# Matmuls of ones at the start, value biases folded by VectorE, Wv's low half on VectorE, and a new call order, in a cross-attention and FFN kernel

## The chip, the cores and the metric

The kernel runs on the eight cores of one Trainium2 chip. Each core takes 4 of the 32 batches and all weights, and no core talks to another. The metric is the device time of the slowest core in microseconds. The five engines are TensorE (PE; its weight loads are PEld), VectorE (DVE), ScalarE (ACT), GpSimd (POOL) and SyncE (SP), which issues most transfers.

## What is computed

For each batch there are 100 tokens of 512 features (x) and 361 context rows of 256 features, the last 16 of which are the "dca" rows.

```python
xn  = layernorm(x)
q   = ln_head(xn @ Wq + bq)                   # 16 heads of 32
k,v = ln_head(y_main @ Wk + bk), y_main @ Wv + bv
kd,vd = ln_head(y_dca @ Wkd + bkd), y_dca @ Wvd + bvd
ctx = softmax(q k^T * SCALE) v + softmax(q kd^T * SCALE) vd
x1  = x + ctx @ Wo + bo
t   = layernorm(x1)
h   = silu(bitlinear(t, w1)) * bitlinear(t, w2)
out = x1 + bitlinear(h, w3)                   # ternary weights, activations rounded to 8 bits
```

The rows of a softmax sum to one, so the value biases add (bv + bvd) @ Wo to every token. The kernel adds this row to bo instead of adding bv and bvd to the values.

## The kernel before, in words

Each batch b passes through these stages. K and V come from three row tiles (128, 128 and 89 rows), Q from one of 100 rows. An fp32 product in the projections is written as three products of a high and a low part (`high_*` on ScalarE or VectorE rounds to the high part, `low_*` subtracts it from the full value). `bias_k`, `square_k`, `var_k`, `k_norm` (POOL's power) and `norm_k` normalise K's heads, then `turn_k` transposes on TensorE and `affine_k` copies back with the weights of the norm; Q does the same. `scores(b, g, i)` makes the scores of two heads, `row_max` (VectorE) takes their maxima and copies the dca columns out, `softmax` (ScalarE) takes exp with the maximum as bias and accumulates the row sums in `rsum`. `turn_p`/`copy_pt` transpose the probabilities, and `context` multiplies them by V. `dca_shift`, `softmax_dca`, `dca_scale`, `turn_d`, `copy_d` and `context_d` do the same for the dca part.

The sum of a row is divided out at the end. `spread_r(b)` (L1738) inverts the 16 sums of each token, and copies each result 32 times into RE, 100x512. `turn_r` transposes RE, `copy_r` copies it to CF, and `norm_ctx` multiplies. `project_o`, `add_x`, the `t_*` calls and the FFN follow: `gate`, `lift`, `swish`, `gate_up`, `hidden`, the `z_*` calls, `turn_h`, `down`, `finish`. The FFN weights come in twelve pieces, each loaded by SyncE into one of four places, summed (`sum_piece`) and rounded (`round_piece`) on ScalarE, and clipped on VectorE (`ternary_piece`).

TensorE waits for eight constants that POOL makes, then transposes and spreads K's bias, and starts K's projection (`project_k`, the waits inside it in `project_y`). Q's projection (L568) waits for `low_x` on VectorE and for both pieces of Wq's low part; `pe.wait_ge(k_biased, 3)` stands ahead of it. `fold_bias` on TensorE (L550) multiplies bvs = bv + bvd, broadcast, by the four chunks of Wo; `fold_bias` on VectorE (L1629) adds bo. POOL's queue begins with low_y(0), x_norm(0), clear_vb (a fill of VB with zeros, L394), and the low parts of the second half of Wq and of all of Wv (L409).

Each engine runs its own hand-written list of calls in order, with semaphores between the lists. The last argument of a call is its bank of PSUM (0 to 7), and a bare `pe.wait_ge` ahead of a TensorE call waits until the bank it takes is free again. SyncE's list interleaves loads with `place_dca_v(u)`, four small transfers each that put the dca values into VB.

## Time and profile before

| | |
|---|---|
| median of 3 runs | 193.39 us (191.79 to 193.48) |
| profiled execution, its own time | 192.65 us |
| its span on the slowest core (core 3) | 190.8 us |
| spans of the other cores | 186.8 to 190.1 us |
| busy, core 3 | PE 173.6, DVE 160.6, ACT 155.6, POOL 78.0 us |
| chain that ended last | PE 55%, DVE 20%, ACT 10%, issue 7%, DMA 4% |

The busy times belong to one core. The chain is followed back from the last instruction to what released it at each step. All times in the rows are microseconds from the start of the span of core 3, unless marked ns. "Idle before" in square brackets is how long the engine waited ahead of an instruction, and for whom.

### The profile page before, as it was taken

How to read it: one execution, taken by the hardware profiler on the slowest of the kernel's cores; microseconds unless marked ns; L12 is line 12 of the kernel's file. 1: busy time of each engine (PE TensorE's matmuls, PEld its weight loads, DVE VectorE, ACT ScalarE, POOL GpSimd, SP SyncE). 2: the span in 40 equal slices, each digit the busy share in tenths (PEclk: the TensorE clock that was granted, in tenths of full speed). 3: DMA queues.
4: the chain of work that ended last, by engine and by line, in shares of the span. 5: the costliest groups of instructions: out<-in, count | busy, mean ns of one | idle time of the engine just before them, and what ended most of it. 6: DMA issues, size and time to landing. Idle time of an engine off the chain costs nothing.

```text
span 190.8 us, 3848 instructions; the slowest of 8 cores (186.8 to 190.8 us)
## 1 busy us (share of the span) xinstructions
PE 173.6 (91%) x1338; PEld 119.3 (63%) x1338; DVE 160.6 (84%) x350; ACT 155.6 (82%) x342; POOL 78.0 (41%) x56
## 2 busy tenths in 40 slices
PE   0689699999999999599999999999999999999991
PEld 0548466676766467467775776776565777676650
DVE  0789979999998999975888967979799899999951
ACT  3324647999999997678999999999999999976970
POOL 4084548499599659006199106400501003011110
PEclk9999879999999999958999999999999999999998
DMA  5999998400205146400000005742000000001022
GB/s 125 230 312 258 333 261 306 169 5 2 81 3 156 19 144 170 141 3 2 2 3 0 0 8 146 210 135 116 5 2 0 3 0 3 0 0 43 0 63 71
DMA packets 8388, 16.84 MB, mean 88 GB/s; under 512 B 2758, under 2 KB 3782, under 8 KB 8368
## 3 DMA queue, kind: packets, MB, share of 16 engines
q1 hardware_dynamic: 8364, 16.58, 29.2%
q8 instruction: 11, 0.18, 0.4%
q14 instruction: 9, 0.07, 0.1%
q10 hardware_dynamic: 4, 0.00, 0.0%
HBM read 15.63 MB, written 0.82 MB: 86 GB/s over the span
## 4 chain that ended last, share of the span: by engine, by line
PE 55%; DVE 20%; ACT 10%; issue 7%; DMA 4%; SPq 0%; POOL 0%; DVEq 0%; ACTq 0%
PE Z L504 17%; PE Z L638 8%; PE Z L631 7%; ACT Pb L1238 5%; PE Z L649 4%; DMA XC<-x 4%; PE Z L686 4%; PE Z L576 4%; DVE WS L1847 3%; ACT W L1120 2%; DVE SG L1832 2%; DVE zmax L1853 2%; PE Z L602 2%; DVE nmax L1719 2%; PE Z L667 1%
## 5 line engine op out<-in xcount | busy, mean ns | idle before, releaser
L1238 ACT ACTIVATE Pb<-Z,nmax 100x345 f32<-100x345 f32 x64 | 34.8, 557 | 3.3 <-DVE nmax L1719 3.0
L402 POOL TENSOR_TENSOR kr<-kvar,half 128x16 f32<-128x16 f32 (+1 forms) x9 | 26.3, 2930 | 17.6 <-DVE kvar L1703 17.5
L1719 DVE TENSOR_REDUCE nmax<-Z 100x2 f32<-100x690 f32 x32 | 27.7, 866 | 0.0
L638 PE MATMUL Z<-ident,Pb 100*128 100x100 f32 (+1 forms) x192 | 23.5, 257 | 0.6 <-ACT Pb L1238 0.5
L638 PEld LDWEIGHTS Z<-ident,Pb 100*128 100x128 f32 (+1 forms) x192 | 19.0, 148 | 7.7 <-issue 3.8
L1252 ACT ACTIVATE PTs<-Z 128x400 f32<-128x400 f32 (+1 forms) x48 | 22.5, 510 | 0.5 <-PE Z L638 0.2
L399 POOL TENSOR_TENSOR CNlow<-CF,CNhigh 128x400 fp32r<-128x400 f32 x4 | 4.1, 1034 | 43.8 <-DVE CNhigh L1773 43.8
L686 PE MATMUL Z<-W,XQT 128*100 128x512 fp8e4 (+1 forms) x96 | 21.5, 362 | 0.1
L631 PE MATMUL Z<-KT,QT 32*100 32x361 f32 x128 | 18.3, 523 | 0.4 <-ACT Pb L1238 0.2
L1120 ACT ACTIVATE W<-RAW,wscale 128x1408 int8<-128x1408 f32 x12 | 17.5, 1475 | 0.2 <-DVE wscale L1758 0.2
L1112 ACT ACTIVATE W<-RAW 128x1408 fp8e4<-128x1408 f32 x12 | 16.6, 1388 | 0.0
L686 PEld LDWEIGHTS Z<-W,XQT 128*100 128x100 bf16 x96 | 11.3, 125 | 5.7 <-issue 0.4
L1238 ACT ACTIVATION_READ_ACCUMULATOR Pb<-Z,nmax 100x1 f32 x64 | 13.7, 213 | 0.0
L1718 DVE COPY SD<-Z 100x32 f32<-100x32 f32 x32 | 6.0, 186 | 7.7 <-PE Z L631 7.4
L649 PE MATMUL Z<-PTs,V 128*32 128x100 f32 (+1 forms) x384 | 12.1, 261 | 0.0
L1195 ACT ACTIVATE Ksq<-Kb 128x512 f32<-128x512 f32 (+1 forms) x12 | 7.6, 632 | 5.1 <-DVE Kb L1694 5.0
L649 PEld LDWEIGHTS Z<-PTs,V 128*32 128x32 f32 (+1 forms) x384 | 8.4, 113 | 4.5 <-ACT PTs L1252 2.3
L710 PE MATMUL Z<-W,HQT 128*100 128x512 fp8e4 x44 | 10.7, 379 | 0.0
L1763 DVE TENSOR_SCALAR W<-W 128x1408 fp8e4<-128x1408 int8 x12 | 10.5, 881 | 0.0
L402 POOL TENSOR_TENSOR qr<-qvar,half 100x16 f32<-100x16 f32 x3 | 9.4, 3118 | 2.2 <-DVE qvar L1680 2.2
L1215 ACT ACTIVATE KT<-Z,norm 128x512 f32<-128x512 f32 (+1 forms) x12 | 8.8, 742 | 1.3 <-PE Z L602 1.2
L1709 DVE TENSOR_TENSOR Kb<-Kb,kr 128x512 f32<-128x512 f32 (+1 forms) x12 | 9.6, 801 | 0.0
(197 smaller groups left out, 457.9 us busy)
## 6 DMA issues: line engine op xcount, KB each, us to landing
RAW<-w1r SPq DMA_DIRECT2D x4, 704.0 KB, 15.9
RAW<-w2r SPq DMA_DIRECT2D x4, 704.0 KB, 4.5
RAW<-w3r SPq DMA_DIRECT2D x4, 704.0 KB, 4.5
Yf<-yT SPq DMA_DIRECT2D x4, 361.0 KB, 7.7
wqf<-wq SPq DMA_DIRECT2D x2, 512.0 KB, 9.5
wof<-wo SPq DMA_DIRECT2D x1, 1024.0 KB, 12.1
XC<-x SPq DMA_DIRECT2D x4, 200.0 KB
out<-OUT SPq DMA_DIRECT2D x4, 200.0 KB
```

The source lines that it names most:

```text
L402: pool.tensor_tensor(dst, src, half[0:rows, 0:n], ALU.pow).then_inc(ready, 1)
L504: mm = pe.matmul(out_, l, r, start=n == 0, stop=n == len(terms) - 1)
L631: mm = pe.matmul(S[k + j][0:S1, 0:S2], QT[b % 2][r, g, :], KT[b % KTS][r, g, :], start=True, stop=True)
L638: mm = pe.transpose(S[k][0:ROWS[c], j * S1:j * S1 + S1], Pb[0:S1, g % 2, j, c * P:c * P + ROWS[c]], ident[0:S1, 0:S1])
L649: mm = pe.matmul(S[k][HD * j:HD * j + HD, g * S1:g * S1 + S1], V[b % 2][0:K, c, HD * h:HD * h + HD], PTs[CH * (g % 2) + c][0:K, j * S1:j * ...
L686: mm = pe.matmul(S[k][0:S1, 0:NCOL[n]], XQT[t % 2][:, c * S1:c * S1 + S1], W12[w][:, c * HID + NOFF[n]:c * HID + NOFF[n] + NCOL[n]], start ...
L710: mm = pe.matmul(S[k][0:S1, :], HQT[:, i * S1:i * S1 + S1], W3[:, i * QD:i * QD + QD], start=i == 0, stop=i == HC - 1)
L1112: act.activation(ternary_place(q), raw_place(q), ACT.Abs, accum_out=wabs[:, q:q + 1], saturate=False).then_inc(f_abs, 1)
L1120: act.activation(rounded_place(q), raw_place(q), ACT.Copy, scale=wscale[:, n:n + 1]).then_inc(f_rounded, 1)
L1238: act.activation(Pb[0:S1, g % 2, j, :], S[k][0:S1, 0:MAIN], ACT.Exp, bias=nmax[b % 2][:, h:h + 1], accum_out=rsum[b % 2][:, h:h + 1]).then ...
L1252: act.activation(PTs[CH * (g % 2) + c][0:ROWS[c], :], S[k][0:ROWS[c], 0:GROUP * S1], ACT.Copy).then_inc(pt_copied, 1)
L1719: dve.tensor_reduce(nmax[b % 2][:, h:h + 2], Z[0:S1, k:k + 2, 0:MAIN], X, ALU.max, negate=True).then_inc(s_max, 1)
```

## The change

- POOL fills `ones` with its first instruction, and TensorE waits for that alone before eight matmuls of ones by ones (128 columns) into bank 7. Four more follow the spread of K's bias.
- POOL fills VB before low_y(0), and makes no low half of Wv; VectorE does, after the variance of K's second tile.
- The product of the value biases with Wo is made on VectorE: `fold_bv(c)` scales chunk c of wof by bvs and adds the chunk before. One matmul of ones then sums the 128 rows.
- `spread_r` becomes `invert_sums`: one reciprocal over 100x512 elements, which reads each sum 32 times.
- ScalarE waits ahead of each batch's first softmax for the inversion and the scaling two batches back.
- The lists of all engines have a new order, and PSUM banks are given anew.

```diff
@@ gpsimd
+            pool.memset(ones[:, :], 1.0).then_inc(ones_set, 1)
             pool.memset(one[:, :], 1.0).then_inc(one_set, 1)
...
-            pool.memset(ones[:, :], 1.0).then_inc(const_ready, 1)
...
+            clear_vb()
             low_y(0)
             x_norm(0)
-            clear_vb()
             low_w(Wq, wqf, slice(2, 4), wq_high, 2, q_ready2)
-            low_w(Wv, wvf, slice(0, KC), wv_high, 1, v_ready)
             low_y(1)
...
             low_y(2)
+            low_w(Wo, wof, slice(2, 4), wo_high, 1, o_ready)
+            q_norm(1)
...
             k_norm(3, 0)
+            residual(0)
+            residual(1)
+            residual(2)
             low_ctx(0)
@@ sync
             place_dca_v(0)
+            place_dca_v(1)
             load_y(3)
-            place_dca_v(1)
+            place_dca_v(2)
             load_piece(4)
-            place_dca_v(2)
             place_dca_v(3)
             place_dca_v(4)
-            load_piece(5)
             place_dca_v(5)
             place_dca_v(6)
+            place_dca_v(7)
+            load_piece(5)
             load_piece(6)
-            place_dca_v(7)
@@ tensor
+            def warm_up(k, n):
+                for _ in range(n):
+                    pe.matmul(S[k][:, 0:P], ones[:, :], ones[:, :], start=True, stop=True)
...
             def fold_bias(k):
-                pe.wait_ge(bvs_ready, 1)
-                pe.wait_ge(wo_loaded, 16)
-                for c in range(QC):
-                    mm = pe.matmul(S[k][:, :], bvs[:, c:c + 1].to_broadcast([P, P]), wof[:, c, :], start=c == 0, stop=c == QC - 1)
-                mm.then_inc(bo_done, 1)
+                pe.wait_ge(bv_folded, QC)
+                pe.matmul(S[k][:, :], ones[:, :], wof[:, QC - 1, :], start=True, stop=True).then_inc(bo_done, 1)
...
+            pe.wait_ge(ones_set, 1)
+            warm_up(7, 8)
+            pe.wait_ge(const_ready, 7)
+            turn_bias(1)
+            spread_bias(3)
+            warm_up(7, 4)
             project_k(0, 0, 6)
             project_k(0, 1, 7)
+            pe.wait_ge(k_biased, 1)
+            turn_x(0, 6)
+            project_k(0, 2, 5)
+            project_dca_k(2)
+            pe.wait_ge(b_copied, 1)
+            project_q(0, 1)
+            project_v(0, 0, 0)
...
+            scores(1, 1, 1, 6)
             context(0, 3, 0)
             pe.wait_ge(pt_copied, 12)
+            fold_bias(3)
+            pe.wait_ge(p_exp, 20)
+            project_k(3, 0, 4)
+            turn_p(1, 0, 0, 5)
+            pe.wait_ge(p_exp, 22)
+            turn_p(1, 0, 1, 1)
+            turn_x(3, 2)
+            pe.wait_ge(bo_ready, 1)
+            project_v(2, 0, 3)
+            pe.wait_ge(p_exp, 24)
+            turn_r(0, 6)
@@ scalar, softmax
+                if h == 0:
+                    need(act, r_recip, b - 1)
+                    need(act, d_ready, b - 1)
@@ vector
-            def spread_r(b):
+            def invert_sums(b):
                 need(dve, rt_done, b)
                 dve.wait_ge(p_exp, H * (b + 1))
                 if b == 0:
+                    dve.wait_ge(bo_done, 1)
+                dve.reciprocal(heads(RE[:, :]), spread(rsum[b % 2][:, :], HD)).then_inc(r_recip, 1)
+
+            def fold_bv(c):
+
+                if c == 0:
+                    dve.wait_ge(bvs_ready, 1)
                     dve.wait_ge(o_ready, 2)
-                    dve.wait_ge(bo_done, 1)
-                then(dve.reciprocal(rrec[b % 2][:, :], rsum[b % 2][:, :]))
-                dve.tensor_copy(heads(RE[:, :]), spread(rrec[b % 2][:, :], HD)).then_inc(r_spread, 1)
+                    dve.tensor_scalar(wof[:, 0, :], wof[:, 0, :], bvs[:, 0:1], None, ALU.mult).then_inc(bv_folded, 1)
+                else:
+                    dve.wait_ge(bv_folded, c)
+                    dve.scalar_tensor_tensor(out=wof[:, c, :], in0=wof[:, c, :], scalar=bvs[:, c:c + 1], in1=wof[:, c - 1, :],
+                                             op0=ALU.mult, op1=ALU.add).then_inc(bv_folded, 1)
...
+            low_w(Wk, wkf, slice(1, 2), wk_high, 2, k_ready)
             stats_x(0)
-            low_w(Wk, wkf, slice(1, 2), wk_high, 2, k_ready)
             moments_x(0)
+            bias_k(0, 0, 6)
             norm_x(0)
-            bias_k(0, 0, 6)
             low_w(Wq, wqf, slice(0, 2), wq_high, 1, q_ready)
             var_k(0, 0)
+            low_x(0, 6)
             bias_k(0, 1, 7)
-            low_x(0, 3)
-            bias_k(0, 2, 1)
+            bias_k(0, 2, 5)
             var_k(0, 1)
+            low_w(Wv, wvf, slice(0, KC), wv_high, 1, v_ready)
...
+            row_max(1, 0, 1, 4)
+            row_max(1, 1, 0, 1)
+            invert_sums(0)
+            fold_bias(3)
+            norm_k(2, 1)
+            row_max(1, 1, 1, 6)
...
+            row_max(2, 0, 1, 0)
+            row_max(2, 1, 0, 6)
+            invert_sums(1)
+            row_max(2, 1, 1, 3)
+            dca_scale(1)
...
+            dca_shift(2)
+            invert_sums(2)
+            add_x(1, 7)
+            dca_scale(2)
...
+            invert_sums(3)
+            gate_up(1, 1, 7)
             t_max(2)
+            dca_scale(3)
```

## Rows read from the trace of the kernel before

**Rows 1.** Cores of the chip: span, mean granted TensorE clock.

```profile
core 2: 186.8 us, clock 0.997
core 3: 190.8 us, clock 0.970
```

**Rows 2.** Stretches of core 3: length, busy per engine, clock, DMA share, GB/s.

```profile
60.00:80.00 20.00, 17.79 (x164) 11.62 (x163) 18.45 (x30) 17.02 (x38) 13.05 (x5) 1.00 0.42 125
80.00:136.00 56.00, 55.17 (x541) 38.70 (x543) 45.61 (x110) 53.32 (x138) 19.96 (x11) 0.94 0.17 53
158.00:182.00 24.00, 23.62 (x135) 15.74 (x134) 23.25 (x55) 20.07 (x34) 3.19 (x5) 1.00 0.03 9
```

**Rows 3.** Timeline of the head, VectorE and POOL: start, duration, engine, line, operation.

```profile
12.78 1.81 POOL L395 MEMSET VB<- 128x2048 f32 x1
12.87 2.00 DVE L1652 TENSOR_SCALAR XN<-XC,xmv,xr 100x512 f32<-100x512 f32 x1 [0.67 <-POOL xr L402]
15.38 1.21 DVE L1589 TENSOR_TENSOR Wqlow<-wqf,Wqhigh 128x1024 fp32r<-128x1024 f32 x1
17.22 2.31 DVE L1703 TENSOR_SCALAR kvar<-kvar 128x16 f32<-128x16 f32 x1
21.83 2.40 DVE L1703 TENSOR_SCALAR kvar<-kvar 128x16 f32<-128x16 f32 x1
35.81 0.17 DVE L1703 TENSOR_SCALAR kvar<-kvar 128x16 f32<-128x16 f32 x1
36.50 0.53 DVE L1652 TENSOR_SCALAR XN<-XC,xmv,xr 100x512 f32<-100x512 f32 x1
```

**Rows 4.** TensorE's projections: two rows of the timeline, two of the chain.

```profile
21.26 0.47 PE L576 MATMUL Z<-Wqhigh,XNThigh 128*100 128x512 f32 x1 [1.79 <-DVE Kb L1694]
26.76 0.50 PE L504 MATMUL Z<-Wvhigh,Y0high 128*128 128x512 f32 x1
...
21.26 4.45 PE Z L576 x12
41.39 2.80 PE Z L576 x12
```

**Rows 5.** The stop in the middle: four rows of the timeline, two of the chain.

```profile
74.33 2.39 POOL L399 TENSOR_TENSOR Wolow<-wof,Wohigh 128x1024 fp32r<-128x1024 f32 x1
75.06 2.20 DVE L1673 SCALAR_TENSOR_TENSOR Qb<-mq,Qb 100x512 f32<-100x512 f32 x1
78.18 0.55 ACT L1238 ACTIVATE Pb<-Z,nmax 100x345 f32<-100x345 f32 x1 [2.98 <-DVE nmax L1719]
79.41 0.66 PE L602 MATMUL Z<-ident,Kb 128*128 128x128 f32 x4 [1.80 <-ACT Pb L1238]
...
85.53 2.30 PE Z L504 x6
97.26 1.50 PE Z L504 x6
```

**Rows 6.** Timeline of the bias fold on TensorE, and a three-operand operation of VectorE.

```profile
64.18 3.59 PE L554 MATMUL Z<-wof,bvs 128*128 128x512 f32 x8
...
62.54 0.69 DVE L1673 SCALAR_TENSOR_TENSOR Qb<-mq,Qb 100x512 f32<-100x512 f32 x1
```

**Rows 7.** Groups of VectorE by line: busy us, mean ns, idle before.

```profile
L1744 DVE RECIPROCAL rrec<-rsum 100x16 f32<-100x16 f32 x4 | 1.0, 248 | 0.0
L1612 DVE RECIPROCAL kr<-root 128x48 f32<-128x48 f32 x1 | 0.4, 436 | 0.0
L1745 DVE COPY RE<-rrec 100x512 f32<-100x512 f32 x4 | 1.7, 427 | 0.1
```

**Rows 8.** Timeline: batch 2's first maximum and its first exponential.

```profile
101.52 0.87 DVE L1719 TENSOR_REDUCE nmax<-Z 100x2 f32<-100x690 f32 x1
102.42 0.55 ACT L1238 ACTIVATE Pb<-Z,nmax 100x345 f32<-100x345 f32 x1
```

**Rows 9.** SyncE's last transfers into VB, and their reader on the chain.

```profile
71.66 3.26 SPq L321 DMA_DIRECT2D VB<-VD x4
...
88.18 0.89 PE Z L667 x8
```

More of the change, by code:

```diff
@@ L140, in build @@
         dmax, dsum, drec, drat = (sb(n, [S1, H], F32, early) for n in ("dmax", "dsum", "drec", "drat"))
-        rrec = [sb(f"rrec{i}", [S1, H], F32, early) for i in range(2)]
         KT, V = [None] * KTS, [None, None]
@@ L862, in _ @@
+            turn_q(2, 4)
+            pe.wait_ge(ctx_normed, 1)
+            turn_p(1, 1, 1, 0)
+            pe.wait_ge(pt_copied, 16)
+            turn_k(2, 2, 5)
+            turn_p(1, 1, 2, 3)
+            pe.wait_ge(k_biased, 11)
+            pe.wait_ge(q_biased, 4)
+            scores(1, 3, 0, 6)
+            pe.wait_ge(pt_copied, 17)
+            pe.wait_ge(p_exp, 28)
+            scores(1, 3, 1, 0)
+            project_k(3, 2, 2)
             pe.wait_ge(kt_full, 9)
-            project_v(2, 0, 4)
@@ L954, in _ @@
-            pe.wait_ge(qt_full, 4)
-            pe.wait_ge(pt_copied, 34)
-            scores(3, 0, 1, 3)
+            turn_p(2, 0, 0, 0)
+            pe.wait_ge(p_exp, 38)
+            project_v(2, 2, 6)
+            pe.wait_ge(pt_copied, 25)
+            turn_d(1, 0)
+            turn_p(2, 0, 1, 1)
+            pe.wait_ge(p_exp, 40)
+            scores(2, 2, 0, 3)
+            pe.wait_ge(v_copied, 9)
+            scores(2, 2, 1, 6)
+            pe.wait_ge(d_copied, 2)
+            turn_p(2, 0, 2, 0)
@@ new lines, in _ @@
+            context(1, 3, 5)
+            pe.wait_ge(pt_copied, 26)
+            turn_r(1, 1)
+            context_d(1, 5)
+            pe.wait_ge(x1_ready, 1)
+            turn_p(2, 1, 0, 2)
+            pe.wait_ge(p_exp, 42)
+            project_v(3, 0, 3)
+            pe.wait_ge(pt_copied, 28)
+            turn_p(2, 1, 1, 2)
+            pe.wait_ge(ctx_normed, 2)
+            scores(2, 3, 0, 4)
+            pe.wait_ge(rt_copied, 2)
+            scores(2, 3, 1, 0)
+            pe.wait_ge(v_copied, 10)
@@ L992, in _ @@
[L992 to L996 removed]
+            project_v(3, 2, 5)
+            lift(0, 1, 6)
+            pe.wait_ge(z_done, 1)
+            turn_t(1, 7)
+            turn_p(3, 0, 0, 4)
+            pe.wait_ge(gated, 2)
+            gate(0, 2, 0)
+            pe.wait_ge(ctx_normed, 3)
+            turn_p(3, 0, 1, 1)
+            pe.wait_ge(v_copied, 12)
+            pe.wait_ge(z_done, 2)
@@ new lines, in _ @@
+            softmax(0, 4, 0)
+            softmax(0, 5, 1)
+            affine_k(1, 0, 2)
+            copy_pt(0, 0, 1, 6)
+            square_k(1, 2)
+            round_piece(0)
+            softmax(0, 6, 0)
+            copy_pt(0, 0, 2, 7)
+            softmax(0, 7, 1)
+            softmax(0, 8, 2)
+            softmax(0, 9, 3)
+            affine_q(1, 0)
+            copy_pt(0, 1, 0, 5)
+            copy_pt(0, 1, 1, 3)
+            copy_pt(0, 1, 2, 6)
+            square_k(2, 0)
+            square_q(2)
@@ new lines, in _ @@
+            softmax(1, 11, 2)
+            square_k(3, 1)
+            affine_q(2, 4)
+            copy_pt(1, 1, 1, 0)
+            affine_k(2, 2, 5)
+            sum_piece(6)
+            copy_pt(1, 1, 2, 3)
+            softmax(1, 12, 6)
+            softmax(1, 13, 7)
+            softmax(1, 14, 0)
+            copy_pt(1, 2, 0, 4)
+            softmax(1, 15, 1)
+            copy_pt(1, 2, 1, 2)
+            sum_piece(7)
+            copy_pt(1, 2, 2, 7)
+            copy_pt(1, 3, 0, 6)
+            copy_pt(1, 3, 1, 1)
```

1302 lines of the change are left out of this document (593 added, 709 removed).

## Prediction, made before the changed kernel ran

> **What bounds the kernel now.** I read the spans first. The profiled execution took 192.65 us and its slowest core spans 190.8, so 1.85 us lie around the span, and the median of 193.39 stands 0.74 above it; the fastest core has 186.8 us and a higher mean clock of TensorE [rows 1]. The table by stretches then shows who is full when [rows 2]. In 60 to 80 us VectorE holds 18.45 of 20 us and TensorE only 17.79. In 80 to 136 TensorE holds 55.17 of 56 and ScalarE 53.32, while VectorE has about a fifth of its time free. In 158 to 182 both VectorE and TensorE are full. No engine alone is the bound: the three are coupled, and a stop is cheap only where the next engine has work queued.
>
> The timeline of the head shows VectorE held up. Its normalisation of x takes 2.00 us beside POOL's fill of VB, and 0.53 later; two tiny operations on kvar take 2.31 and 2.40 us, beside POOL's low halves of Wq and Wv, and 0.17 otherwise [rows 3]. TensorE therefore starts Q's projection at 21.26, after 1.79 us idle, and needs 4.45 us for twelve matmuls that take 2.80 later: part of them runs at the lower of its two clock levels [rows 4]. The middle has one large stop: VectorE loses 1.5 us on a multiply at 75.06, beside POOL's low half of Wo. Its next maximum is late, so ScalarE idles 2.98 us ahead of 78.18 and TensorE 1.80 ahead of 79.41, and behind that six projection matmuls take 2.30 us on the chain that take 1.50 later, the lower clock again [rows 5].
>
> **The head.** The VB fill goes first on POOL, when VectorE still waits for its first load; its readers are transfers long behind. Free, and the normalisation gets its 1.4 us back. Wv's low half leaves POOL for VectorE, where the equal one for Wq took 1.21 us [rows 3]; it replaces 2.23 us of being held, 1.0 gained on VectorE and 2.4 on POOL. Two additions of K's bias, 0.6 us each, now stand behind the low half of x that Q's projection needs. So that projection starts 1.4 + 1.2 = 2.6 us earlier. It also stops waiting for them, and with a shorter pause ahead of it the low clock may not come: up to 1.65 more, 4.45 − 2.80. V's projection at 26.76 [rows 4] then moves by about 4.2. The added matmuls of ones stand where TensorE has nothing to do, eight ahead of the first transposes, four in the pause before K's projection; their own cost is 0, and up to 1 if they run over into it. If they raise the clock early, K's first tile still waits for its low half from VectorE, so I add nothing for it. VectorE and TensorE are both full behind the head, which hands the gain on. I take −4.0, bounds −1.0 and −5.0.
>
> **The middle stop.** POOL's second Wo piece stands some fifteen VectorE operations earlier, and batch 1's first maxima stand ahead of a K bias. I take the 2.98 us of ScalarE as gone, and 1.0 of the roughly 2 us that the lower clock cost behind it (0.8 on the six matmuls shown, the rest on the transposes and scores before them), since new pauses may bring it back: −4.0. Bounds: 0, if the Wo piece only holds VectorE elsewhere, and −5.0.
>
> **The bias fold.** TensorE had eight recorded passes in one piece of 3.59 us; one matmul of two passes needs 0.9, so −2.7 there. VectorE gets four operations of 512 columns, at most 0.69 us each: +2.7 [rows 6]. The stretch is tighter on VectorE than on TensorE [rows 2], so I count +1.0, bounds −1.5 and +2.7.
>
> **The inversion.** This part decides. Before, each batch took a reciprocal of 16 sums (0.25) and a copy that widens it to 512 (0.43). After, one reciprocal runs over all 512 elements. It takes 248 ns for 16 and 436 for 48 elements, 5.9 ns for each further one [rows 7]. So 512 need 0.25 + 496 × 0.0059 = 3.2 us, and each batch costs 2.45 more; VectorE's load grows by 9.8 us. No row has 512 elements: the lower bound is the copy's 0.43, the upper this 3.2, and I take 3.2, since two rows fix the slope.
>
> The Trainium skill (VectorE: DVE Perf Modes, First, the fixed hardware budget) says that a reciprocal repeats its divide eight times. The slope of the rows is smaller than eight passes, so the sum goes by the rows and the rule is rival D.
>
> How much of 9.8 reaches the end? Batch 2's first exponential starts at 102.42, when VectorE's maximum for it, begun at 101.52, has just ended: ScalarE has no lead [rows 8]. The new order puts three maxima ahead of batch 1's inversion, and a run of ScalarE copies beside batch 2's. Batch 0's stands between two maxima, ahead of fold_bias on VectorE, and TensorE's project_v(2,0,3) needs that bank back. From the end of the bias matmul, a short inversion with the fold behind it gives the bank back after 1.3 us, one of 3.2 after 3.9; TensorE has a projection (1.5) and three groups of transposes (about 0.35 each) until it asks, 2.5. So it stops for 1.4 at once, and ScalarE's next maximum is late by 2.45. I count 2.4 for batch 0, 2.2 for batch 1, 1.2 for batch 2, and 2.4 for batch 3, whose successors run where VectorE has nothing free: +8.2, bounds +2.4 and +9.8.
>
> **The rest** is reordering. The 32 transfers into VB ended near 75 and their reader came at 88.18 [rows 9]; one more group ahead of a Y load and three ahead of a piece of W shift these by a few us each, inside that cover; should a piece be late, ScalarE's next sum of it stops for the difference. Three residual adds of POOL now stand ahead of low_ctx(0), whose input comes later still. The new waits ahead of a batch's softmax concern inversions two batches back. I count 0.
>
> **The sum:** 192.65 − 4.0 − 4.0 + 1.0 + 8.2 = 193.85, so 193.9 us, 0.3% above the median of before.
>
> **Rivals.**
> A. *The order hides the inversions.* For it: VectorE's free fifth, 10 us in 80 to 136, and filler beside two of them. Against: the zero lead and the bank. Only batch 3's 2.4 is paid: 192.65 − 8 + 1.0 + 2.4 = 188.0.
> B. *The inversions starve ScalarE and TensorE, and the clock falls behind them.* Place: batches 0 and 1. Price: about 2.0 each, as behind 79.41, and the 1.0 taken above: 193.85 + 5.0 = 198.9. It decides from the point where both run dry together as at 78 to 79.4 [rows 5]. For it: it happened so. Against: an idle piece did not lower the clock on every core; core 2's mean is 0.997.
> C. *A reciprocal of a spread input costs no more than the copy.* Nothing in rows 7 speaks for it. 192.65 − 8 + 1.0 − 1.0 = 184.7.
> D. *The divide takes eight passes an element.* One pass is (0.69 − 0.16)/512 = 1.03 ns, with 0.16 as what a reciprocal has left at no elements; 512 then take 4.4 us, 1.2 more a batch: 198.7. The page's rule would give this. Rows 7 contradict it, so its chance is small.
> The change does what it says in each case; only C has it cheaper than it looks.
>
> **The numbers.** A measurement of this kernel tells about 1% from no change: 191.5 to 195.3. My own case has 0.43 and 190.5 to 197 of its own; 0.06 of it is faster, 0.22 the same, 0.15 slower. A has 0.22 and C 0.06, both faster; B 0.22 and D 0.07, both slower. Together: faster 0.34, same 0.22, slower 0.44. Both signs hold much, so the range is wide, 187.0 to 199.5; it leaves out C and the outer parts of A, B and D, some 0.2.
>
> **What would show it.** Q's first projection matmul near 18.7 and no 2.4 us operation on kvar for Wv; ScalarE's long idle piece before batch 1 gone; the bias matmul at 0.9; four reciprocals of 100x512 at 3.2 us, with ScalarE or TensorE idle behind them for a maximum. Reciprocals of 0.5 would be C, of 4.4 D; at 3.2 without new idle time A; a low granted clock in 65 to 110 speaks for B. The prediction fails most easily if the head's 4 us are lost at an engine that is full behind it, or if VectorE's free fifth swallows more than I count.

## The result and the profile after

The changed kernel takes 207.99 us (median of 4 runs, 207.42 to 211.83); the kernel before took 193.09 beside it. The ratio is 1.0765, with a 95% interval of 1.0717 to 1.0812: 14.8 us slower. The forecast was 193.9, no difference, with a range up to 199.5. It was wrong by 14 us.

All differences below are taken from such ratios to the kernel before, times 193.1 us; they leave out runs that the chip disturbed (ten of fourteen in e12, whose median lies 2.3 us above its ratio, elsewhere some tenths), and the pages of e2, e3 and e7 are of such runs. A figure behind ± is the 95% interval.

The cores of the changed kernel, span and mean granted clock of TensorE (they answer to [rows 1]):

```profile
core 2: 198.8 us, clock 0.974
core 4: 206.0 us, clock 0.933
core 5: 196.9 us, clock 0.974
```

The same work ends 9.1 us apart on cores 4 and 5, and the later core has the lower clock. The profile page's first part, and the stretches of core 4 that answer to [rows 2] (busy us of TensorE, its weight loads, VectorE, ScalarE, POOL, then the clock):

```profile
PE 180.5 (88%) x1356; PEld 127.5 (62%) x1356; DVE 174.7 (85%) x351; ACT 156.1 (76%) x342; POOL 75.5 (37%) x55
...
60.00:80.00 20.00, 17.90 (x186) 11.67 (x184) 18.00 (x31) 17.26 (x42) 9.94 (x5) 0.91 0.17 45
80.00:136.00 56.00, 48.11 (x413) 35.26 (x414) 49.92 (x100) 45.47 (x109) 26.77 (x13) 0.92 0.24 77
158.00:182.00 24.00, 21.85 (x204) 16.08 (x201) 20.81 (x43) 17.84 (x38) 1.58 (x2) 0.86 0.01 1
```

In 80 to 136 us TensorE falls from 55.17 busy to 48.11, ScalarE from 53.32 to 45.47, while VectorE rises from 45.61 to 49.92. No engine is full here, while TensorE and ScalarE wait for VectorE, as the rows further down show.

The four inversions by group, and what VectorE does from the first one on (timeline: start, duration, engine, line, operation):

```profile
L1752 DVE RECIPROCAL RE<-rsum 100x512 f32<-100x512 f32 x4 | 13.4, 3344 | 1.6 <-PE Z L554 1.6
...
77.52 3.35 DVE L1752 RECIPROCAL RE<-rsum 100x512 f32<-100x512 f32 x1 [1.60 <-PE Z L554]
80.79 0.63 DVE L1641 TENSOR_TENSOR Bo<-Z,Bo 100x512 f32<-100x512 f32 x1
81.33 0.68 DVE L1718 TENSOR_TENSOR Kb<-Kb,kr 128x512 f32<-128x512 f32 x1
81.93 0.18 DVE L1727 COPY SD<-Z 100x32 f32<-100x32 f32 x1
82.03 0.87 DVE L1728 TENSOR_REDUCE nmax<-Z 100x2 f32<-100x690 f32 x1
```

3.34 us each, 3.2 predicted. Behind each of the four, TensorE stops, and behind the first two ScalarE stops for a maximum. The bracket is the idle time ahead of the operation and what ended it:

```profile
81.47 0.51 PE L506 MATMUL Z<-Wvhigh,Y0high 128*128 128x512 f32 x1 [1.63 <-DVE Bo L1641]
82.93 0.55 ACT L1247 ACTIVATE Pb<-Z,nmax 100x345 f32<-100x345 f32 x1 [3.76 <-DVE nmax L1728]
...
110.78 0.55 ACT L1247 ACTIVATE Pb<-Z,nmax 100x345 f32<-100x345 f32 x1 [2.07 <-DVE nmax L1728]
112.17 0.37 PE L656 MATMUL Z<-ident,DE 100*128 100x100 f32 x2 [2.20 <-DVE DE L1745]
...
133.62 0.56 PE L637 MATMUL Z<-ident,Pb 100*128 100x100 f32 x4 [2.48 <-DVE XC L1796]
...
165.97 0.56 PE L612 MATMUL Z<-ident,RE 100*128 100x100 f32 x4 [1.79 <-DVE RE L1752]
```

The first row is the one that the prediction foresaw: the projection project_v(2,0,3) asks for the bank that the sum of the value bias still holds, because that sum stands behind the inversion.

The clock does not fall behind each of them. Finer stretches of core 4, in the columns of [rows 2]:

```profile
72.00:76.00 4.00, 3.38 (x33) 1.71 (x36) 3.69 (x7) 3.89 (x9) 3.80 (x1) 0.60 0.03 6
80.00:112.00 32.00, 27.05 (x230) 19.04 (x230) 29.88 (x62) 27.00 (x69) 18.11 (x8) 1.00 0.21 66
112.00:124.00 12.00, 11.83 (x88) 9.31 (x89) 8.28 (x20) 9.38 (x23) 4.54 (x3) 0.72 0.38 115
132.00:140.00 8.00, 6.38 (x90) 4.98 (x94) 5.78 (x13) 4.50 (x10) 0.25 (x1) 0.79 0.06 25
168.00:176.00 8.00, 7.63 (x51) 5.57 (x51) 5.31 (x13) 5.50 (x9) 1.03 (x1) 0.57 0.01 2
```

It is low behind the stops of batches 1, 2 and 3, and once ahead of the first inversion, at 72 to 76 us, where TensorE had waited 1.65 us for ScalarE. Behind the first inversion it stays at full: from 81.5 to 110 us it is 0.98 or 1.00 on all eight cores.

### The profile page after: what moved, and what is told of

Read it like the earlier page. It is cut to its first block and busy times, and to the rows that moved or that the text cites. A ratio compares the mean times of both kernels' runs of the same rounds, so it can differ in the third digit from the quotient of the medians.

```text
span 206.0 us, 3890 instructions; the slowest of 8 cores (196.9 to 206.0 us)
## 1 busy us (share of the span) xinstructions
PE 180.5 (88%) x1356; PEld 127.5 (62%) x1356; DVE 174.7 (85%) x351; ACT 156.1 (76%) x342; POOL 75.5 (37%) x55
## 5 line engine op out<-in xcount | busy, mean ns | idle before, releaser
L401 POOL TENSOR_TENSOR kr<-kvar,half 128x16 f32<-128x16 f32 (+1 forms) x9 | 27.9, 3096 | 21.1 <-DVE kvar L1712 21.1
L1728 DVE TENSOR_REDUCE nmax<-Z 100x2 f32<-100x690 f32 x32 | 27.7, 865 | 0.0
L637 PE MATMUL Z<-ident,Pb 100*128 100x100 f32 (+1 forms) x192 | 24.4, 262 | 3.5 <-DVE XC L1796 2.5
L637 PEld LDWEIGHTS Z<-ident,Pb 100*128 100x128 f32 (+1 forms) x192 | 19.9, 152 | 8.9 <-DVE XC L1796 3.2
L685 PE MATMUL Z<-W,XQT 128*100 128x512 fp8e4 (+1 forms) x96 | 22.8, 380 | 0.1
L1752 DVE RECIPROCAL RE<-rsum 100x512 f32<-100x512 f32 x4 | 13.4, 3344 | 1.6 <-PE Z L554 1.6
L398 POOL TENSOR_TENSOR CNlow<-CF,CNhigh 128x400 fp32r<-128x400 f32 x4 | 5.6, 1389 | 21.6 <-DVE CNhigh L1791 21.6
L648 PE MATMUL Z<-PTs,V 128*32 128x100 f32 (+1 forms) x384 | 13.3, 282 | 0.0
L401 POOL TENSOR_TENSOR ft<-ft,half 100x1 f32<-100x1 f32 x4 | 2.3, 568 | 29.2 <-DVE ft L1815 29.2
L648 PEld LDWEIGHTS Z<-PTs,V 128*32 128x32 f32 (+1 forms) x384 | 9.5, 123 | 3.9 <-issue 2.4
L709 PE MATMUL Z<-W,HQT 128*100 128x512 fp8e4 x44 | 10.8, 380 | 0.5 <-ACT HQT L1312 0.5
L630 PEld LDWEIGHTS Z<-KT,QT 32*100 32x100 f32 x128 | 6.8, 165 | 6.5 <-ACT Pb L1247 2.5
```

The source lines that it names most:

```text
L401: pool.tensor_tensor(dst, src, half[0:rows, 0:n], ALU.pow).then_inc(ready, 1)
L630: mm = pe.matmul(S[k + j][0:S1, 0:S2], QT[b % 2][r, g, :], KT[b % KTS][r, g, :], start=True, stop=True)
L637: mm = pe.transpose(S[k][0:ROWS[c], j * S1:j * S1 + S1], Pb[0:S1, g % 2, j, c * P:c * P + ROWS[c]], ident[0:S1, 0:S1])
L648: mm = pe.matmul(S[k][HD * j:HD * j + HD, g * S1:g * S1 + S1], V[b % 2][0:K, c, HD * h:HD * h + HD], PTs[CH * (g % 2) + c][0:K, j * S1:j * ...
L685: mm = pe.matmul(S[k][0:S1, 0:NCOL[n]], XQT[t % 2][:, c * S1:c * S1 + S1], W12[w][:, c * HID + NOFF[n]:c * HID + NOFF[n] + NCOL[n]], start ...
L709: mm = pe.matmul(S[k][0:S1, :], HQT[:, i * S1:i * S1 + S1], W3[:, i * QD:i * QD + QD], start=i == 0, stop=i == HC - 1)
```

## The experiments

**e1: the inversion in two steps again.** Everything else of the change stays.

```diff
-                dve.reciprocal(heads(RE[:, :]), spread(rsum[b % 2][:, :], HD)).then_inc(r_recip, 1)
+                then(dve.reciprocal(rrec[b % 2][:, :], rsum[b % 2][:, :]))
+                dve.tensor_copy(heads(RE[:, :]), spread(rrec[b % 2][:, :], HD)).then_inc(r_recip, 1)
```

> The changed kernel with the old way to invert: a reciprocal of the 16 sums and a copy that spreads them, four times. Nothing else differs. Theory 1, the inversions make the whole loss: each one of 3.34 us saves VectorE 2.65 us, 10.6 in all, and the stops behind them (ScalarE 3.8, 2.1 and 2.8 us, TensorE 1.6, 2.2 and 2.5 us in the changed kernel) go too, with the low clock behind these; the time falls from 208 to 188 to 192 us. Theory 2, the new order and the value-bias fold are bad by themselves (VectorE operations held beside POOL at 65.7 and 128.4, TensorE short of work): only the 8 to 10.6 us of the inversions come back, 197.5 to 200 us.

Measured: 190.68 us, ratio 0.9913 (0.9877 to 0.9949), so 1.7 us faster than before. The inversions alone cost 1.0765 − 0.9913 = 0.085, or 16.5 us (±1.2); all the rest of the change is worth 1.7, where the forecast had 7.0. The rows of its slowest core, core 7:

```profile
L1753 DVE RECIPROCAL rrec<-rsum 100x16 f32<-100x16 f32 x4 | 1.0, 243 | 0.3 <-PE Z L555 0.3
L1754 DVE COPY RE<-rrec 100x512 f32<-100x512 f32 x4 | 1.7, 427 | 0.1
...
PE 173.4 (92%) x1356; PEld 122.8 (65%) x1356; DVE 164.8 (87%) x355; ACT 154.6 (82%) x342; POOL 75.6 (40%) x55
...
80.00:136.00 56.00, 55.30 (x527) 39.57 (x526) 51.62 (x118) 55.88 (x135) 27.33 (x14) 1.00 0.26 80
```

In the last row, with the new order and short inversions VectorE is busy for 51.62 of 56 us here, not 45.61 as in [rows 2]: the new order has already moved six more microseconds of VectorE's work into this stretch, and leaves 4.4 us free instead of 10.4. The inversions are 2.67 us longer each, (3344 − 243 − 427) ns, and two of them fall into it (the changed kernel has them at 106.6 and 129.7).

The timelines of ScalarE in both traces (core 7 of e1, core 4 of the changed kernel) show when each batch begins, by its first exponential:

| | batch 1 | batch 2 | batch 3 | last exponential | end |
|---|---|---|---|---|---|
| e1 | 72.3 | 100.0 | 129.6 | 149.8 | 188.8 |
| changed | 70.6 | 102.5 | 141.1 | 161.4 | 206.0 |
| later by | −1.7 | 2.4 | 11.5 | 11.5 | 17.2 |

The loss grows by 4.1 over inversion 0 (77.5 us), by 9.1 over inversions 1 and 2 (106.6 and 129.7) and by 5.7 behind the last exponential, where inversion 3 stands (162.6). So each costs 4.1 to 5.7, and no batch dominates.

What ScalarE does between batch 1's first exponential and batch 3's shows where the time goes. The two stretches, e1 and then the changed kernel, in the columns of [rows 2] (ScalarE's busy time is the fourth), and ScalarE's largest wait in the second (us in all, times, longest):

```profile
72.32:129.57 57.25, 54.76 (x546) 38.96 (x545) 52.98 (x119) 57.13 (x137) 30.57 (x14) 1.00 0.29 90
70.61:141.10 70.49, 60.78 (x546) 43.44 (x545) 60.43 (x116) 58.43 (x138) 30.57 (x14) 0.90 0.23 73
...
ACT Pb L1247 <- DVE nmax L1728: 7.8, 5, 3.8
```

In e1 ScalarE has work for 57.13 of 57.25 us: it is the full engine of this stretch, and has nothing to make up a wait with. In the changed kernel it stands idle for 12 of 70.49 us, 7.8 of them until VectorE's maxima and most of the rest until TensorE.

**e2: the long inversion in the order before the change.** The kernel before, with one reciprocal over 512 elements instead of the two steps, and a wait ahead of a batch's exponentials that keeps its input intact.

```diff
+                if h == 0:
+                    need(act, r_spread, b - 1)
...
-                then(dve.reciprocal(rrec[b % 2][:, :], rsum[b % 2][:, :]))
-                dve.tensor_copy(heads(RE[:, :]), spread(rrec[b % 2][:, :], HD)).then_inc(r_spread, 1)
+                dve.reciprocal(heads(RE[:, :]), spread(rsum[b % 2][:, :], HD)).then_inc(r_spread, 1)
```

> The kernel before with one reciprocal over 100x512 in place of the two instructions, all else and the order as before. Theory 1: VectorE is loaded by 10.6 us more and the stops behind each add to it, so 193.1 becomes 203 to 210 us. Theory 2: an order in which other work stands around the inversions hides some of them, 193.1 plus 5 to 8 is 198 to 201 us.

Measured: 203.29 us, ratio 1.0534 (1.0444 to 1.0624): 10.3 us (±1.7) for 4 × 2.67 = 10.7 us of VectorE's time. So the inversions cost their whole length in the old order too, where VectorE had the free fifth of [rows 2]: that free time hid nothing that this run can tell. The new order makes it 16.5.

**e3: half of it.** The changed kernel, inverting 256 elements and copying them to the other 256.

```diff
-                dve.reciprocal(heads(RE[:, :]), spread(rsum[b % 2][:, :], HD)).then_inc(r_recip, 1)
+                then(dve.reciprocal(heads(RE[:, :])[:, :, 0:HD // 2], spread(rsum[b % 2][:, :], HD // 2)))
+                dve.tensor_copy(heads(RE[:, :])[:, :, HD // 2:HD], heads(RE[:, :])[:, :, 0:HD // 2]).then_inc(r_recip, 1)
```

> The changed kernel with a reciprocal over half of the elements (100x256, about 1.65 us by the slope) and a copy of that half to the other (0.3 us): about 1.95 us for each inversion, where the changed kernel has 3.34 and the two-step form 0.68. If the loss is in proportion to what VectorE is held (theory 1 without a threshold), the time lies about halfway, near 198 to 200 us. If the loss comes from the stops alone, which begin once a spare of some 1 to 1.5 us is used up, the time lies nearer to the two-step form, 193 to 196.

Measured: 198.08 us, ratio 1.0271 (1.019 to 1.0353). By its groups:

```profile
L1752 DVE RECIPROCAL RE<-rsum 100x256 f32<-100x256 f32 x4 | 7.0, 1745 | 1.9 <-PE Z L554 1.9
L1753 DVE COPY RE<-RE 100x256 f32<-100x256 f32 x4 | 1.8, 454 | 0.1
```

That is 4 × (1745 + 454 − 243 − 427) ns = 6.1 us more than in e1, for 1.0271 − 0.9913, or 6.9 us. The next 4.6 us, up to the full inversion, cost 9.5. So the price of a microsecond on VectorE seems not to be fixed, and to rise with what stands there already; with ±1.7 us on either difference this run alone does not show it, and e7 asks again.

**e4: no matmuls of ones.** The two-step kernel without both warm_up calls.

```diff
-            warm_up(7, 8)
...
-            warm_up(7, 4)
```

> The two-step form without the twelve matmuls of ones. If they are worth something, K's first projection matmuls start 0.43 us apart instead of 0.23 and the time is 0.5 to 1.5 us above the two-step form; if VectorE's low half of Wk and the loads set the head, it is the same within 0.5 us.

Measured: 190.58 us, ratio 0.9899 (0.9839 to 0.996), the same as e1 (0.3 us below it, ±1.4). No gain from the ones can be seen where the change puts them.

**e5: matmuls of ones in the four stops.** A question to the clock: in the changed kernel, ten more matmuls of ones ahead of each wait at which TensorE stopped.

```diff
+            def fill(k, n):
+                for _ in range(n):
+                    pe.matmul(S[k][:, 4 * S1:], ones[:, :], ones[:, 0:112], start=True, stop=True, skip_group_check=True)
...
+            fill(0, 10)
             pe.wait_ge(bo_ready, 1)
...
+            fill(5, 10)
             turn_d(1, 0)
...
+            fill(1, 10)
             pe.wait_ge(x1_ready, 2)
...
+            fill(6, 10)
             turn_r(3, 3)
```

> The changed kernel with ten more matmuls of ones (128 x 112 each) in each of the four stops of TensorE that stood behind the inversions: ahead of the wait for the value bias (batch 0), of turn_d(1), of the wait for the second residual sum and of turn_r(3). They write columns that nobody reads. Between its slowest and its fastest core the changed kernel showed 9.1 us of span for 8.7 us of time at half clock; so theory A (about half of the inversions' price is TensorE at the low clock after each stop) expects 208 to fall to 199 to 203, with a granted clock above 0.97 on every core. Theory B (the price is VectorE's queue alone, and the low clock only fills waits that would be there anyway) expects 207 to 210, the clock raised and the time not. If the matmuls of ones run past the end of a stop they cost up to 1 us each (a gain smaller by up to 4).

They share a bank with the open sums of the context, and this changes those sums; the kernel is read for its time alone. Measured: 203.93 us, ratio 1.0575 (1.0541 to 1.0609), 3.7 us faster than the changed kernel. On its slowest core, core 7, and on its timeline:

```profile
core 4: 199.8 us, clock 0.971
core 7: 200.7 us, clock 0.982
...
79.00 2.41 PE L501 MATMUL Z<-ones 128*128 128x112 f32 x20
...
110.70 3.82 PE L501 MATMUL Z<-ones 128*128 128x112 f32 x20 [1.89 <-ACT PTs L1270]
```

The lowest clock is 0.971 where it was 0.933, and over all runs the mean clock of the eight cores is 0.977 to 0.983, where the changed kernel has 0.944 to 0.953. So the low clock behind the stops is worth about 3.7 us (±1.1) of the 16.5, and probably more, since the second group missed its stop: TensorE was idle for 1.89 us ahead of it and then spent up to 3.8 on ones. Whether the ones also bring the cores closer together stays open: they end 2.4 us apart here, but 3.4 to 6.5 in this kernel's other five runs, and 4.7 to 10.9 in the four of the changed kernel. Neither theory's number was met: A had 199 to 203, B 207 to 210. The clock is a real part and the smaller one; 16.5 − 3.7 = 12.8 us (±1.0) stay, 2.1 more than the 10.7 us of work.

**e6: the bias fold as before.** The two-step kernel with the eight passes on TensorE, and VectorE's four operations gone.

```diff
-                pe.wait_ge(bv_folded, QC)
-                pe.matmul(S[k][:, :], ones[:, :], wof[:, QC - 1, :], start=True, stop=True).then_inc(bo_done, 1)
+                pe.wait_ge(bvs_ready, 1)
+                pe.wait_ge(wo_loaded, 16)
+                for c in range(QC):
+                    mm = pe.matmul(S[k][:, :], bvs[:, c:c + 1].to_broadcast([P, P]), wof[:, c, :], start=c == 0, stop=c == QC - 1)
+                mm.then_inc(bo_done, 1)
...
-            fold_bv(0)
...
```

> The two-step kernel (190.7) with the value bias folded as before the change: eight passes of matmuls over wof on TensorE at the same place in its order, and the four operations of VectorE gone. The record of before has 3.59 us on TensorE; the four operations took 2.65 + 1.2 + about 0.7 each on VectorE. Theory A (VectorE is what bounds 60 to 136 us, each us on it counts at 1.0 to 1.6) expects 186.5 to 189. Theory B (TensorE has no more room there than VectorE) expects 191 to 193. No difference (190.7 within 0.8) would say that both have slack where the fold stands.

Measured: 191.39 us, ratio 0.9924 (0.9893 to 0.9954), no difference to e1 (0.2 us, ±0.9). In the changed kernel the four operations cost VectorE 4.6 us (3 × 1383 and 478 ns by their groups), because one of them runs beside an operation of POOL and is held; TensorE's part is 1.1:

```profile
L554 PE MATMUL Z<-wof,ones 128*128 128x512 f32 x2 | 1.1, 645 | 0.0
...
65.65 2.65 DVE L1762 SCALAR_TENSOR_TENSOR wof<-wof,bvs 128x512 f32<-128x512 f32 x1
```

**e7: long inversions in batches 0 and 1 only.**

```diff
+                if b < 2:
                     dve.reciprocal(heads(RE[:, :]), spread(rsum[b % 2][:, :], HD)).then_inc(r_recip, 1)
+                else:
+                    then(dve.reciprocal(rrec[b % 2][:, :], rsum[b % 2][:, :]))
+                    dve.tensor_copy(heads(RE[:, :]), spread(rrec[b % 2][:, :], HD)).then_inc(r_recip, 1)
```

> The changed kernel with the long inversion in batches 0 and 1 alone; batches 2 and 3 invert in two steps. If each of the four inversions costs the same, half of the 17.3 us between the two-step kernel and the changed one is left: 199.3. Theory A (the early ones delay everything behind them, the late ones meet a thinner order with work of the next layer to fill in) expects 201 to 205. Theory B (the late ones, at 129 and 162 us, stand at the end of a chain where nothing fills in) expects 194 to 198.

Measured: 197.57 us, ratio 1.0204 (1.0148 to 1.026). Two inversions cost 5.6 us (±1.3) over e1 for 5.3 us of work, the other two 10.8 (±1.4) on top of them. Early or late does not explain this: e3 gives nearly the same for half of the work in all four. Again the second half of the work is the dear one.

**e8: Wv's low half back on POOL,** in the two-step kernel.

```diff
             low_w(Wq, wqf, slice(2, 4), wq_high, 2, q_ready2)
+            low_w(Wv, wvf, slice(0, KC), wv_high, 1, v_ready)
             low_y(1)
...
             var_k(0, 1)
-            low_w(Wv, wvf, slice(0, KC), wv_high, 1, v_ready)
             var_k(0, 2)
```

> The two-step kernel with the low half of Wv back on POOL, behind the second part of Wq and ahead of the second input (its place before the change). The first product of V then starts later by up to the 3.3 us by which the change brought it forward (23.4 against 26.8 us). Theory A (the head is on the path: the start of V sets the first stretch) expects 192.5 to 194. Theory B (the later stretches are bounded by the work of VectorE and ScalarE, and a head 3 us shorter is given back) expects 190 to 191.5, since VectorE also loses 1.2 us of work.

Measured: 191.04 us, ratio 0.9888 (0.9856 to 0.9921): no loss, though V's first product waits for POOL:

```profile
23.94 0.50 PE L508 MATMUL Z<-Wvhigh,Y0high 128*128 128x512 f32 x1 [1.47 <-POOL Wvlow L399]
```

**e9 and e10: is either engine the bound of the two-step kernel?** e9 takes the row maximum of two of four head groups over half of the columns, which leaves half of those scores out of the maximum. e10 leaves the term with Wv's low half out of the products of V.

The edit of e9, and then that of e10:

```diff
-                dve.tensor_reduce(nmax[b % 2][:, h:h + 2], Z[0:S1, k:k + 2, 0:MAIN], X, ALU.max, negate=True).then_inc(s_max, 1)
+                n = MAIN // 2 if g < 2 else MAIN
+                dve.tensor_reduce(nmax[b % 2][:, h:h + 2], Z[0:S1, k:k + 2, 0:n], X, ALU.max, negate=True).then_inc(s_max, 1)
```

```diff
-                        waits=first if (b, c) == (0, 0) and w is Wk else None).then_inc(done, 1)
+                        waits=first if (b, c) == (0, 0) and w is Wk else None,
+                        pairs=((0, 0), (1, 0)) if w is Wv else ((0, 0), (1, 0), (0, 1))).then_inc(done, 1)
```

> The two-step kernel (190.7) with 5.8 us of VectorE's work taken out: in the first two head groups of each batch the row maximum is taken over half of the columns (16 reductions, of 866 ns each at 100x690, about 0.36 us shorter). It leaves out half of those scores from the maximum. Theory A (VectorE's queue sets the end, which is why longer inversions count at 1.6) expects 182 to 186. Theory B (VectorE has become long only where it stops TensorE; in the two-step kernel TensorE is busy 55.3 of 56 us in the stretch from 80 to 136 us and sets the end) expects 189 to 191.

> The two-step kernel with 5.6 us of TensorE's work taken out: the products of V leave out the term with the low half of Wv (24 matmuls of 128x512 at 0.233 us). Theory B of the run beside it (TensorE sets the end) expects 184.5 to 187; theory A (VectorE does) expects 189.5 to 191. If both cuts give 2 to 3 us each, the two engines share the bound, and neither's work can be added for nothing.

Measured: e9 189.28 us, ratio 0.9791 (0.9742 to 0.9839), 2.4 us below e1; e10 190.56 us, ratio 0.9880 (0.984 to 0.9919), 0.6 below it and inside both intervals. From their profile pages:

```profile
PE 171.7 (92%) x1356; PEld 120.7 (64%) x1356; DVE 160.4 (85%) x355; ACT 154.6 (82%) x342; POOL 76.6 (41%) x55
...
PE 170.6 (90%) x1332; PEld 119.3 (63%) x1332; DVE 164.8 (87%) x355; ACT 154.6 (82%) x342; POOL 75.5 (40%) x55
```

So TensorE, busy for 55.30 of 56 us in e1, is not what sets its end: 5.6 us less work for it bought 0.6 (±1.0). Its busy time fell by only 2.8, as the profiled core of e10 has the lower clock (0.964 against 0.980). VectorE's maxima took 5.7 us less (22.0 for 27.7), its sum 4.4 less, and that bought 2.4 (±1.2). Both theories' numbers missed, and neither names the engine that is full. e9's stretch from batch 1's first exponential to batch 3's:

```profile
71.37:128.62 57.25, 55.14 (x549) 39.32 (x549) 50.83 (x122) 57.13 (x137) 31.43 (x15) 1.00 0.29 90
```

It is 57.25 us long with ScalarE busy for 57.13, both to the hundredth as in e1, although VectorE has 2.1 us less work in it. So ScalarE sets the length of this stretch in e1, as far as traces can tell; no run takes work off ScalarE to test it, and what sets the part behind it stays open.

**e11 and e12: the two stops of before, one at a time, in the kernel before.** e11 moves POOL's second low half of Wo ahead of Q's root for batch 2. e12 makes the head's two moves: the fill of VB first on POOL, Wv's low half on VectorE.

The edit of e11, on POOL, and then that of e12, whose last addition is on VectorE:

```diff
             k_norm(2, 1)
+            low_w(Wo, wof, slice(2, 4), wo_high, 1, o_ready)
             q_norm(2)
             k_norm(2, 2)
-            low_w(Wo, wof, slice(2, 4), wo_high, 1, o_ready)
```

```diff
+            clear_vb()
             low_y(0)
             x_norm(0)
-            clear_vb()
...
-            low_w(Wv, wvf, slice(0, KC), wv_high, 1, v_ready)
...
             var_k(0, 1)
+            low_w(Wv, wvf, slice(0, KC), wv_high, 1, v_ready)
```

> The kernel before the change with one move: POOL takes the low half of Wo's second part ahead of the variance of Q of batch 2 and not behind the last root of K's batch 2, so that it no longer runs beside VectorE's held operation at 75 us. The forecast put 4.0 us on that stop. Theory A (the stop was worth its 4.0) expects 189 to 190.5. Theory B (the batches behind it take the time back) expects 192 to 193.5, with batch 1's first exponential earlier by 2 or more and the last exponential as late as before.

> The kernel before the change with the two moves of the head alone: VB cleared first on POOL, and the low half of Wv taken by VectorE behind the second variance of K. The forecast put 4.0 us on the head. Theory A (the head counts) expects 189 to 190.5; theory B (given back behind it, as putting Wv back on POOL in the two-step kernel cost nothing) expects 192 to 193.5.

Measured: e11 189.92 us, ratio 0.9843 (0.98 to 0.9886), 3.0 us faster than before; e12 194.71 us, ratio 0.9957 (0.9911 to 1.0004) from four runs, 0.8 us, which may be nothing. e11's timeline against [rows 5]:

```profile
64.94 2.36 POOL L399 TENSOR_TENSOR Wolow<-wof,Wohigh 128x1024 fp32r<-128x1024 f32 x1
64.97 3.07 DVE L1763 TENSOR_SCALAR W<-W 128x1408 fp8e4<-128x1408 int8 x1
77.35 0.55 ACT L1238 ACTIVATE Pb<-Z,nmax 100x345 f32<-100x345 f32 x1 [0.23 <-DVE nmax L1719]
```

POOL's operation still holds VectorE for 2.2 us (the same conversion takes 0.88 at 94.95), but it now holds one for which nobody waits: ScalarE's 2.98 us of idle time are 0.23.

e12's head, on its slowest core, does not get shorter at all. Q's projection starts at 19.42, 1.8 us earlier than in [rows 4], but V's at 27.55, 0.8 later:

```profile
24.78 0.69 DVE L1636 BATCH_NORM_STATS2 xstat<-XC 100x6 f32<-100x512 f32 x1 [3.49 <-DMA XC<-x]
25.39 0.41 DVE L1598 TENSOR_TENSOR DKT<-Z,bT 128x256 f32<-128x256 f32 x1
...
25.85 1.77 PE L533 MATMUL Z<-centre,DKT 128*64 128x128 f32 x8 [3.40 <-DVE DKT L1598]
```

VectorE now reaches the statistics of the next x before its load has landed, and TensorE waits for what stands behind them. On the average of the eight cores V's projection starts at 25.4 us (26.0 before) and the first exponential at 44.7 (45.4 before).

**e13: the same inversions, a few operations later.** In the changed kernel the first three stand behind the operations for which TensorE waited.

```diff
-            invert_sums(0)
             fold_bias(3)
             norm_k(2, 1)
             row_max(1, 1, 1, 6)
+            invert_sums(0)
...
-            invert_sums(1)
             row_max(2, 1, 1, 3)
             dca_scale(1)
+            invert_sums(1)
...
-            invert_sums(2)
             add_x(1, 7)
             dca_scale(2)
+            invert_sums(2)
```

> The changed kernel with three of its four inversions moved a few operations back in VectorE's order and nothing else: inversion 0 behind the sum of the value bias, a product of K's norm and a row maximum; inversion 1 behind a row maximum and the scaling of batch 1's extra keys; inversion 2 behind the residual sum and the scaling of batch 2's. Inversion 3 stays. The work is the same. Theory A (the price is their place: each stood ahead of an operation for which TensorE or ScalarE waited 1.6 to 2.5 us) expects 199 to 203, with the stops of 1.63, 2.20 and 2.48 us gone or under 1. Theory B (the price is VectorE's sum of work) expects 206 to 209.

Measured: 210.0 us, ratio 1.0871 (1.0807 to 1.0936), no faster than the changed kernel. A row of its table of waits (engine, line, what it waited for: us in all, times, longest):

```profile
PE Z L612 <- DVE RE L1752: 6.9, 3, 3.3
```

TensorE's order has the transposes of the inverted sums close behind, so the stops changed their name and stayed. The time of theory A did not come, but neither did its condition, that the stops be gone: the run does not separate the stops from the sum of the work.

**e14: the edits of e11 and e12 together,** in the kernel before.

> The kernel before the change with the low half of Wo taken earlier (which alone gave 189.9) and the two moves of the head (which alone gave 0.996 of before). If the two add up: 189.0 to 189.6. If the head's gain was noise: 189.7 to 190.3. If both draw on the same slack, 190 to 191.

Measured: 191.48 us, ratio 0.9934 (0.9901 to 0.9967). Worse than e11 alone (0.9843) by 1.8 us (±1.0): the head's moves take more than half of the middle's gain back, and the two gains do not add. In the profiled executions the mean span of the eight cores is 186.7 us in both; e14's cores end 4.1 us apart and e11's 2.1, and the slowest counts.

**e15: the same work in short pieces.** Each inversion is cut into four head groups, and in batches 1 to 3 three of them are made earlier, between other operations.

```diff
-            def invert_sums(b):
+            def invert_sums(b, g):
...
+                dve.wait_ge(p_exp, H * b + GROUP * (g + 1))
...
+                dve.reciprocal(heads(RE[:, g * P:(g + 1) * P]), spread(rsum[b % 2][:, GROUP * g:GROUP * (g + 1)], HD)).then_inc(r_recip, 1)
```

> The changed kernel with each inversion cut into its four head groups of 100x128 (each about 0.85 us by 6.5 ns for one of 128 elements; the sum 3.4 us or a little more, as before). In batches 1 to 3 the first three are made as soon as their group's exponentials are done, between other operations of VectorE, and only the last stands where the whole inversion stood; in batch 0 the four stand around the sum of the value bias and one product of K's norm. Theory A (one operation longer than VectorE's lead stops TensorE) expects 193 to 198, near the 190.7 of the two-step kernel. Theory B (the sum of VectorE's work sets the time) expects 201 to 208; at one us for one us of work and no low clock it would be 201.

Measured: 207.32 us, ratio 1.0721 (1.0648 to 1.0794), the same as the changed kernel. Theory A, that the length of one operation matters, falls. The stops did not go, though: TensorE waits 2.42 us ahead of 84.50 and 1.77 ahead of 166.03.

```profile
L1753 DVE RECIPROCAL RE<-rsum 100x128 f32<-100x128 f32 x16 | 15.0, 940 | 0.3 <-PE Z L554 0.3
```

**The runs in the new order, by VectorE's busy time** on the core of each page:

| kernel | VectorE busy, us | against before, us |
|---|---|---|
| e9 | 160.4 | −4.0 |
| e6 | 162.4 | −1.5 |
| e1 | 164.8 | −1.7 |
| e7 | 169.9 | +3.9 |
| e3 | 170.2 | +5.2 |
| e5 | 174.4 | +11.1 |
| changed | 174.7 | +14.8 |
| e13 | 175.6 | +16.8 |
| e15 | 176.4 | +13.9 |

The time rises with the sum of VectorE's work. A microsecond of it costs about half of one up to 165, about 1.2 up to 170 and about 2 beyond; the last step is clear of the intervals (e7), the first rests on e9's 2.4 us (±1.2). The sum is not all of it: e5 has the changed kernel's work and is 3.7 us faster, and e15 has more of it than e13 and less time. In the old order the kernel before has 160.6 and e2 171.4 at +10.3.

## Why the prediction was wrong

- **The inversion's duration** held: 3.34 us against 3.2, from a slope between 16 and 48 elements. What each adds was put at 2.45; the prediction's own terms give 3.18 − 0.25 − 0.43 = 2.50, and it measured 2.67. Rival D (4.4 us) and rival C (0.5) are out. The Trainium skill (VectorE: DVE Perf Modes, First, the fixed hardware budget) has a repeat count of eight for the divide; read as eight passes an element, which is D, it does not agree with the 3.34 us of this trace.
- **What of it reaches the end** failed; this is the term of 8.2 us, bounds 2.4 and 9.8, that measured 16.5. The prediction counted at most one microsecond of time for one of VectorE's work, and took its free fifth in [rows 2] as partial cover. Both halves were wrong. The free fifth covered nothing: even in the order in which it was read, 10.3 of 10.7 us arrived (e2), and the new order had spent six of its ten microseconds (e1). What counted was the zero lead of ScalarE, which the prediction had seen in [rows 8]; in the new order ScalarE is full besides, so a late maximum is lost time. And in the new order a microsecond costs more than itself once enough stands there: 5.3 us cost 5.6, the next 5.3 cost 10.8 (e7). Some 3.7 us of that are the low clock of TensorE behind the stops (e5). Why the other 12.8 us are more than the 10.7 of work stays open. Cutting the inversions into short pieces does not help (e15), and moving them by a few operations does not either (e13), but both runs kept stops of TensorE, so that the stops are not ruled out.
- **The stops** were foreseen in kind: the bank that project_v(2,0,3) asks for, with 1.63 us where 1.4 was worked out, and the next maximum late, with ScalarE idle 3.76 us. Rival B named the low clock behind them, at 2.0 us a stop in two batches, 198.9 in all. It is the rival that came nearest, and still 9 us short, on top of a base term that was itself half of what it should be. Its place was wrong in part: the clock stays at 0.98 or 1.00 behind the inversion of batch 0, and falls on core 4 behind those of batches 1, 2 and 3.
- **The head** was to give 4.0 and gave 0.8 or nothing in the old order (e12); in the new one no run takes all of it out. The single steps were there. Core 4 of the changed kernel:

```profile
14.54 0.54 DVE L1661 TENSOR_SCALAR XN<-XC,xmv,xr 100x512 f32<-100x512 f32 x1
15.40 0.63 PE L506 MATMUL Z<-Wkhigh,Y0low 128*128 128x512 f32 x1
15.83 0.63 PE L506 MATMUL Z<-Wklow,Y0high 128*128 128x512 f32 x1
16.85 1.87 DVE L1712 TENSOR_SCALAR kvar<-kvar 128x16 f32<-128x16 f32 x1
18.89 1.89 PE L529 MATMUL Z<-Yd,Wkd 128*128 128x64 f32 x16
20.59 0.45 PE L575 MATMUL Z<-Wqhigh,XNThigh 128*100 128x512 f32 x1
23.43 0.39 PE L506 MATMUL Z<-Wvhigh,Y0high 128*128 128x512 f32 x1
```

  The normalisation is 0.54. This core is the latest of the eight: its K products stand 0.43 us apart at the lower clock (0.79 granted from 14 to 24 us; 0.23 at the higher, as from 23.43 on), and Q's projection starts at 20.59. On the other seven, with 0.96 to 1.00 granted, it starts at 16.9 to 18.9, where 18.7 was predicted. On the average of the eight cores Q's projection starts 2.2 us earlier than before (2.6 predicted), and V's 4.3 earlier (21.7 against 26.0, 4.2 predicted). The step that failed comes next, "VectorE and TensorE are both full behind the head, which hands the gain on". The first exponential, at 43.3 on average against 45.4, is only 2.1 us earlier, so half of the gain is gone before batch 0's scores. V's start is not what that exponential waits for: on core 7 of e8 V starts 1.8 us later than on core 7 of e1 (23.94 against 22.11, with 1.47 us of waiting for the low half of Wv) and the exponential comes 0.6 earlier (44.28 against 44.93). In e12 the head's two moves run into a load instead. How much of the 2.1 us reaches the end, no run shows.
- **The middle stop** was the soundest reading: −4.0 predicted, −3.0 measured (e11). In the whole change it is paid back, because e1 as a whole has only −1.7. The traces show one place: between batch 1's first exponential and batch 3's ScalarE has 57.13 us of work in e1 where it had 45.77 before (78.18 to 126.64 us), so that stretch is 8.8 us longer, while the part behind the last exponential is 5.7 shorter (39.0 against 44.6). That this is what pays it back is read from them and not tested.
- **The bias fold** was +1.0 and measured as nothing (e6, −0.2 ± 0.9).
- **In sum:** inversions 8.3 too low, the rest 5.3 too favourable (−7.0 against −1.7), together 13.6 us, which is the miss from +1.2 to +14.8.

The version to keep is e11: one line of the kernel before moved, 1.6% faster than it, and at least as fast as the best with the new order.

## What to carry to other kernels

An engine's free time in a row of stretches is no cover by itself. Here VectorE had 10 of 56 us free, and 10.7 us of new work cost 10.3; what counted was that ScalarE had no lead on the operations behind. When a change brings both a new order and more work, read the leads and the full engine in the new order; a row of the old one can't tell. Load added to an engine that feeds two others may cost more than its duration, also because a stop can lower the clock of the engine that waits, as three of the four did on core 4; and removing load there gave back less. In e11 the hold of VectorE by POOL's long operation was cured by moving that operation beside one for which nobody waits. A head is shortened when the first operation of the next stage moves: here V's projection came 4.3 us earlier and the first exponential 2.1.
